# Moving phase, comparison and small work off VectorE in a four-stage residual kernel

## The diff under test

GpSimd computes the within-block phases (fV) in two parts, with VectorE's three passes gone; it also fills quant with the first code, and makes the length masks. The indirect gather moves behind that. The lora factors are loaded on ScalarE's queue, and the four lora products run between groups of x on TensorE, their evacuations between groups on ScalarE. The threshold comparison of each slot is done by ScalarE (Relu of the value minus the threshold) by quarters between the reversals, and VectorE's predicated copies go by quarters too. The first response product is issued before the last two groups of x. GpSimd's masked products wait for the finished weight, and VectorE's partial means come later.

```diff
@@ sync
             for g in range(NG):
                 sp.dma_start(xrows[:, g, :], x_rows[g]).then_inc(in_x[g], 16)
-                if g == 9:
-                    sp.dma_start(lb[:, :, :], ...)
-                    sp.dma_start(la[:, :], lora_A)...
@@ gpsimd
+            pool.wait_ge(S["init"], 1)
+            g.tensor_copy(quant[:, :, :]..., scodes[:, 0, :].unsqueeze(2).to_broadcast([P, 16, P])
+                          ).then_inc(S["init"], 1)
+            pool.wait_ge(S["par_chain"], TAU_STEPS)
+            for h0, h1 in FACTOR_PARTS:
+                hs = slice(h0, h1)
+                link(g.tensor_tensor(tV[:, hs, :], par[:, 3, hs].unsqueeze(2).to_broadcast([P, h1 - h0, RS]),
+                                     ramp[:, 0:RS].unsqueeze(1).to_broadcast([P, h1 - h0, RS]), ALU.mult))
+                link(g.tensor_scalar(fV[:, hs, :], tV[:, hs, :], phase[:, 0:1], ROUND, ALU.add, ALU.add))
+                link(g.tensor_scalar(fV[:, hs, :], fV[:, hs, :], ROUND, None, ALU.subtract))
+                g.tensor_tensor(fV[:, hs, :], fV[:, hs, :], tV[:, hs, :], ALU.subtract).then_inc(S["sinV_in"], 1)
+            pool.wait_ge(in_x[NG - 1], 16)
             pool.wait_ge(S["in_cond"], 16)
             g.indirect_dma_start(wsel[:, :], ...)
+            pool.wait_ge(S["in_len"], 32)
+            g.tensor_copy(lenf[:, :, :], leni[:, :, :]).then_inc(S["len_sb"], 1)
+            pool.wait_ge(S["len_sb"], 1)
+            for c in range(NC):
+                g.tensor_scalar(keep[:, c, :], ...)
+                last = g.tensor_scalar(mask2[:, c, :], ...)
+            last.then_inc(S["masks"], 1)
...
+            pool.wait_ge(S["weff"], 4)
+            pool.wait_ge(S["masks"], 1)
             for i in range(NPAIR):
                 pool.wait_ge(S["conv_used"], i + 1 if i < NPAIR - 1 else ALL_USED)
@@ scalar
+            act.dma_start(lb[:, :, :], lora_B.rearrange("(t p) r -> p t r", p=P)).then_inc(S["in_lb"], 16)
+            act.dma_start(la[:, :], lora_A).then_inc(S["in_la"], 16)
...
+            def sines_within(k):
+                h0, h1 = FACTOR_PARTS[k]
+                act.wait_ge(S["sinV_in"], k + 1)
+                a.activation(sV[:, h0:h1, :], fV[:, h0:h1, :], ACT.Sin, bias=phase_rad[:, 0:1], scale=-TWO_PI).then_inc(S["sin_done"], 1)
...
             x_evac(5)
+            act.wait_ge(S["lbT_done"], 1)
+            a.mul(lbT[:, :], psX[0][0:R, :], 0.5).then_inc(S["lbT_sb"], 1)
             square(6)
             x_evac(6)
             square(7)
+            sines_within(0)
             x_evac(7)
-            act.wait_ge(S["sinV_in"], 1)
-            for h0, h1 in FACTOR_PARTS:
-                a.activation(sV[:, h0:h1, :], ...)
             x_evac(8)
-            act.wait_ge(S["lbT_done"], 1)
-            a.mul(lbT[:, :], psX[0][0:R, :], 0.5).then_inc(S["lbT_sb"], 1)
-            for g in range(9, 14):
-                x_evac(g)
+            sines_within(1)
+            delta_evac(0)
+            x_evac(9)
+            delta_evac(1)
+            x_evac(10)
+            x_evac(11)
+            delta_evac(2)
+            x_evac(12)
+            delta_evac(3)
+            x_evac(13)
             kernels_out(0)
             x_evac(14)
             x_evac(15)
-            delta_evac(0)
-            delta_evac(1)
             kernels_out(1)
             kernels_out(2)
...
+            def beyond(j, t):
+                act.wait_ge(S["below_ready"], 1)
+                act.wait_ge(S["nrm_sb"], t + 1)
+                if j:
+                    act.wait_ge(S["overlaid"], 4 * (j - 1) + t + 1)
+                a.activation(msk[:, t, :].bitcast(F32), nrm[:, t, :], ACT.Relu, bias=below[:, j:j + 1]).then_inc(S["beyond"], 1)
...
-                    delta_evac(2)
-                    delta_evac(3)
                 else:
                     a.copy(toep[:, i % NSLOT, :, :], hank[:, i % NSLOT, :, ::-1]).then_inc(S["turned"], 1)
+
+                if i < 2 * FAST_SLOTS:
+                    beyond(i // 2, 2 * (i % 2))
+                    beyond(i // 2, 2 * (i % 2) + 1)
@@ vector
-            par_step(v.tensor_tensor, tV[:, :, :], ...)
-            par_step(v.tensor_scalar, fV[:, :, :], tV[:, :, :], phase[:, 0:1], ROUND, ALU.add, ALU.add)
-            v.scalar_tensor_tensor(fV[:, :, :], fV[:, :, :], ROUND, tV[:, :, :], ALU.subtract, ALU.subtract).then_inc(S["sinV_in"], 1)
...
-            for j in range(FAST_SLOTS):
-                link(v.tensor_scalar(msk[:, :, :], nrm[:, :, :], slots[:, 0, j:j + 1], None, ALU.is_gt))
-                link(v.copy_predicated(q4, m16, scodes[:, 1 + j, :].unsqueeze(2).to_broadcast([P, 16, P])))
-                for _ in range(MERGES[j] if j < len(MERGES) else 0):
-                    merge(merged)
-                    merged += 1
-                if j:
-                    for k in PARTS[j - 1:2 * j - 1]:
-                        mean_part(k)
+            def overlay(j, t):
+                dve.wait_ge(S["beyond"], 4 * j + t + 1)
+                v.copy_predicated(q4[:, 4 * t:4 * t + 4, :], m16[:, 4 * t:4 * t + 4, :],
+                                  scodes[:, 1 + j, 4 * t:4 * t + 4].unsqueeze(2).to_broadcast([P, 4, P])).then_inc(S["overlaid"], 1)
+            for t in range(4):
+                overlay(0, t)
+            merge(0)
+            for j in range(1, FAST_SLOTS):
+                overlay(j, 0)
+                overlay(j, 1)
+                merge(2 * j - 1)
+                overlay(j, 2)
+                overlay(j, 3)
+                merge(2 * j)
+            merged = 2 * FAST_SLOTS - 1
@@ tensor
-            for g in range(5, 8):
-                x_transposes(g)
             pe.wait_ge(S["in_lb"], 16)
             for t in range(4):
                 last = m.transpose(psX[0][0:R, t * P:(t + 1) * P], lb[:, t, :], ident[:, :])
             last.then_inc(S["lbT_done"], 1)
-            for g in range(8, 12):
+            for g in range(5, 9):
                 x_transposes(g)
+            delta(0)
+            x_transposes(9)
+            delta(1)
+            x_transposes(10)
+            x_transposes(11)
+            delta(2)
             pe.wait_ge(S["params"], 3)
             pe.wait_ge(S["pow_chain"], 1)
             param_transpose(0, psB[:, 0:H])
             param_transpose(1, psB[:, H:2 * H]).then_inc(S["params_T"], 1)
-            for g in range(12, NG):
-                x_transposes(g)
+            x_transposes(12)
+            delta(3)
+            x_transposes(13)
             impulse_response(0)
-            delta(0)
-            delta(1)
+            x_transposes(14)
+            x_transposes(15)
             pe.wait_ge(S["ksb_ready"], 1)
             impulse_response(1)
             impulse_response(2)
-            delta(2)
-            delta(3)
```

More of the change, by code:

```diff
@@ L23 @@
 K_PARTS = ((0, 8), (8, 16), (16, 32))
-MERGES = (2, 2, 2)
-PARTS = (0, 1, 2)
 TURN_WEFF, LOWER_WEFF = 11, 12
@@ L28 @@
 UPPER_LAG = 4
+TAU_STEPS = 25
 MATRICES = 10
@@ L129, in cond_resid_kernel @@
         n_int = sb("n_int", [P, 1], I32)
+        below = sb("below", [P, FAST_SLOTS])
         cur = sb("cur", [P, 3 + 16])
@@ L177, in cond_resid_kernel @@
             "xt_done slot_ready slot_done turned_first turned conv_done conv_used "
-            "nrm_sb init codes_ready weff wT_done mt_hi_sb mt_lo_sb masks own_ready slots_sb masked mean_part warm sel_eye shifts_ready g_hi_ready g_lo_ready hi_ready lo_ready ymean gsum_ready gmean_ready taps_ready chan gate_th gated y_hi_sb o_sb_act "
+            "nrm_sb init codes_ready weff wT_done mt_hi_sb mt_lo_sb masks own_ready len_sb below_ready beyond overlaid slots_sb masked mean_part warm sel_eye shifts_ready g_hi_ready g_lo_ready hi_ready lo_ready ymean gsum_ready gmean_ready taps_ready chan gate_th gated y_hi_sb o_sb_act "
             "y_done y_sb o_done o_sb").split()}
@@ L231, in _ @@
                 sp.dma_start(xrows[:, g, :], x_rows[g]).then_inc(in_x[g], 16)
-                if g == 9:
-                    sp.dma_start(lb[:, :, :], lora_B.rearrange("(t p) r -> p t r", p=P)).then_inc(S["in_lb"], 16)
-                    sp.dma_start(la[:, :], lora_A).then_inc(S["in_la"], 16)
             sp.dma_start(w_in[:, :, :], weight.rearrange("(t p) i -> p t i", p=P)).then_inc(S["in_w"], 16)
@@ L299, in _ @@
             g.tensor_scalar(d_one[:, :], dcol[:, :], 1.0, None, ALU.add).then_inc(S["d_one_ready"], 1)
+            pool.wait_ge(S["init"], 1)
+            g.tensor_copy(quant[:, :, :].rearrange("p t (g k) -> p (t g) k", k=P), scodes[:, 0, :].unsqueeze(2).to_broadcast([P, 16, P])
+                          ).then_inc(S["init"], 1)
[8 more added lines that the diff above has]
+            pool.wait_ge(in_x[NG - 1], 16)
             pool.wait_ge(S["in_cond"], 16)
@@ L304, in _ @@
                                  bass.IndirectOffsetOnAxis(ap=condi[:, 0:1].bitcast(U32), axis=0)).then_inc(S["sel_in"], 16)
+            pool.wait_ge(S["in_len"], 32)
+            g.tensor_copy(lenf[:, :, :], leni[:, :, :]).then_inc(S["len_sb"], 1)
+            pool.wait_ge(S["len_sb"], 1)
```

(74 more changed lines are left out.)

## What the kernel has to compute

```python
# 1: a long convolution over the 512 steps with a response K per channel, then a length mask
K = 2.0 * einsum('hn,hnl->hl', Ct, exp(dtA[:, :, None] * arange(512))).real
x = x + (irfft(rfft(x, 1024) * rfft(K, 1024)[None])[..., :512] + x * D[:, None]) * mask
# 2: a gate per channel: sigmoid of a 5-tap convolution over the channels' masked means
x = x + x * sigmoid(conv(mean(x, length)))[:, :, None]
# 3: a linear layer; weight + 0.5 * lora_B @ lora_A is scaled per group of 128,
#    quantized to the codebook by thresholds, and the lora product is added again
x = x + x @ (cb[searchsorted(thresholds, (weight + delta) / scale)] * scale + delta).T
# 4: a 32 x 32 matrix chosen by the condition of each batch row
x = x + einsum('bct,bcd->bdt', x, W[condition])
```

## Baseline

| what | before |
|---|---|
| median of three runs | 145.28 us |
| profiled execution's own time | 145.96 us |
| its span in the profile | 142.8 us |
| TensorE matmul busy | 123.2 us (86%) |
| VectorE busy | 110.7 us (78%) |
| ScalarE busy | 62.5 us (44%) |
| GpSimd busy | 28.9 us (20%) |
| first convolution matmul starts | 31.11 us |
| first weight-layer matmul starts | 80.78 us |

### One profiled run, no edit

How to read it: one execution, slowest core, us unless ns; L and a number is a source line. 1 busy time by engine, 2 the same in 40 slices (tenths; PEclk the granted TensorE clock), 3 DMA queues, 4 the chain that set the end, 5 groups by cost and what they waited for, 6 DMA issues and landing times.

```text
span 142.8 us, 2080 instructions
## 1 busy us (share of the span) xinstructions
PE 123.2 (86%) x705; PEld 105.0 (74%) x705; DVE 110.7 (78%) x250; ACT 62.5 (44%) x112; POOL 28.9 (20%) x39
## 2 busy tenths in 40 slices
PE   0396498969993999689999799999999999999991
PEld 0374485649982998689999688888888887888890
DVE  5899999919999999999757999869555555573351
ACT  0387995647503543639996700071111111111131
POOL 7400000005403644619833600000000000000000
PEclk9999959986997799999999999999999999999999
DMA  1899993198990597282700000000112111133313
GB/s 16 264 271 324 310 388 93 45 325 291 271 330 12 148 212 234 69 248 94 246 3 0 0 0 5 0 0 0 73 73 78 73 73 73 73 147 147 147 73 149
DMA packets 14379, 19.22 MB, mean 135 GB/s; under 512 B 5410, under 2 KB 5474, under 8 KB 14370
## 3 DMA queue, kind: packets, MB, share of 16 engines
q1 hardware_dynamic: 13024, 18.75, 40.2%
q0 software_dynamic: 80, 0.26, 0.8%
q10 hardware_dynamic: 1266, 0.09, 0.6%
HBM read 14.56 MB, written 4.54 MB: 134 GB/s over the span
## 4 chain that ended last, share of the span: by engine, by line
PE 53%; DVE 32%; DMA 7%; issue 3%; ACT 1%; SPq 1%; DVEq 0%
PE psC L1001 10%; PE psC L1004 10%; PE psC L1009 10%; PE psC L989 9%; DVE quant L775 6%; DVE msk L772 3%; DMA hank<-kpad 3%; DVE xT L750 3%; DVE pm L490 2%; DMA cb<-in_condB_codebook_dram 2%; DVE quant L802 2%; DVE nrm L708 2%; DMA kpad<-ksb 2%; PE psX L1025 1%; PE psX L1023 1%
## 5 line engine op out<-in xcount | busy, mean ns | idle before, releaser
L989 PE MATMUL psC<-xT,toep 128*128 128x256 f32 (+1 forms) x248 | 41.9, 330 | 5.9 <-DVE xT L750 4.7
L989 PEld LDWEIGHTS psC<-xT,toep 128*128 128x128 f32 x248 | 39.1, 203 | 8.7 <-DVE xT L750 5.3
L870 DVE SCALAR_TENSOR_TENSOR y_lo<-psC,gate,y_hi 128x512 fp32r<-128x512 f32 (+1 forms) x16 | 11.5, 716 | 18.3 <-ACT y_hi L471 18.3
L471 ACT ACTIVATE y_hi<-psC,gate 128x512 fp32r<-128x512 f32 (+1 forms) x16 | 10.3, 662 | 31.9 <-PE psC L1009 12.1
L1001 PE MATMUL psC<-mt_hi,x_hi 128*128 128x512 f32 (+1 forms) x64 | 21.8, 383 | 0.7 <-ACT x_hi L422 0.7
L1004 PE MATMUL psC<-mt_lo,x_hi 128*128 128x512 f32 (+1 forms) x64 | 21.9, 382 | 0.0
L908 PE MATMUL psC<-ident,xrows 128*128 128x128 f32 x64 | 12.1, 354 | 7.2 <-DMA xrows<-in_x_dram 7.2
L415 ACT CAST x_hi<-xT 128x512 fp32r<-128x512 f32 x15 | 9.2, 618 | 17.1 <-DVE xT L750 17.1
L450 ACT COPY toep<-hank 128x1024 f32<-128x1024 f32 x15 | 15.6, 1042 | 2.1 <-DMA hank<-kpad 1.2
L1009 PE MATMUL psC<-mt_hi,x_lo 128*128 128x512 f32 (+1 forms) x64 | 16.2, 380 | 0.0
L908 PEld LDWEIGHTS psC<-ident,xrows 128*128 128x128 f32 x64 | 9.7, 182 | 8.5 <-issue 5.9
(11 more groups left out here) (217 smaller groups left out, 169.5 us busy)
## 6 DMA issues: line engine op xcount, KB each, us to landing
hank<-kpad SPq DMA_DIRECT2D x15, 512.0 KB, 4.3
xrows<-in_x_dram SPq DMA_DIRECT2D x16, 256.0 KB, 7.1
out_dram<-osb SPq DMA_DIRECT2D x8, 256.0 KB, 2.1
out_dram<-quant SPq DMA_DIRECT2D x8, 256.0 KB, 2.0
w_in<-in_L_cond_weight_dram SPq DMA_DIRECT2D x1, 1024.0 KB, 9.3
hank<-kpad SPq DMA_DIRECT2D x2, 256.0 KB, 4.0
wsel_dram<-wsel SPq DMA_DIRECT2D x1, 256.0 KB, 5.5
wrows<-wsel_dram SPq DMA_DIRECT2D x4, 64.0 KB, 4.0
```

Source lines behind the costliest of these rows:

```text
L471: a.activation(y_hi[:, g % 4, part], y_bank(g, step)[:, part], ACT.Copy, scale=gate[:, g:g + 1]).then_inc(S["y_hi_sb"], 1)
L870: v.scalar_tensor_tensor(y_lo[:, g % 4, part], y_bank(g, step)[:, part], gate[:, g:g + 1], y_hi[:, g % 4, part].bitcast(F32), ALU.mult, AL ...
L989: last = m.matmul(conv_bank(i, j)[:, o:o + n], toep[:, i % NSLOT, j, d * P:(d + 1) * P], xh[:, 0:n // GB, :], start=(d == 0), stop=(d == N ...
```

## Measured

Slower: a run takes 2.2% more time than it did.

The kernel after the change took 148.38 us (median of four runs, 147.98 to 150.10), the kernel before 145.51 us in the same sessions. The ratio is 1.0218, with a 95% interval of 1.0126 to 1.0309: slower by about 2.9 us; whether by more than 2% the interval leaves open. The forecast was 142.6 us, a gain. One remark for reading the traces: the profiled execution after the change was the longest of its four, 150.10 us with a span of 147.5 us and a mean granted clock of 0.916, while the other three had spans of 145.4 to 145.6 us and clocks of 0.930 to 0.941.

A forecast was written before the change was run, and what follows sets the result against it. TensorE was taken as the limit in the convolutions, except where VectorE frees PSUM banks late; 145.3 - 5.7 + 3.3 = 142.9 us, less a few tenths for smaller merge waits, gave 142.6 us, range 139.5 to 146.0.

The forecast's parts named there:

- the price of the opening: Opening before the first convolution: first response copy at about 27 us instead of 23.70, about 3.3 us lost.
- ScalarE's queue behind the second sine: Opening: ScalarE waits for GpSimd's second part; sine about 0.9 us, nine copies at 0.5 us each precede the first response's copy.
- the third lora product: Opening, TensorE: stands ahead of the parameter transposes and also waits for ScalarE's queue; no separate size given.
- GpSimd's phases: Opening: four passes over 1,024 columns, start about 10.9 us, second part ready at 21.5 to 23 us, against about 17.7 on VectorE.
- the prediction's two rates: GpSimd phases: 1.18 us for 512 columns of two-operand work; 0.55 us for 128 columns of one-operand work.
- the sum: Convolutions: 2.7 + 1.5 + 1.5 = 5.7 us, nearly all of which should go.
- the waits of 2.71 and 1.50 us: Convolutions: TensorE waits while VectorE, busy with comparisons and predicated copies, frees a PSUM bank late; nearly all should go.
- The 1.5 us: Convolutions: 64 matmuls after the first wait take 11.57 us where four later pairs would take 10.1; nearly all should go.
- The work after the convolutions: Stage after the convolutions: claimed unchanged.
- The tail that was named: Opening: GpSimd, sharing memory access with VectorE, ends at 26 us; opening 7 us longer, 146.5 us; chance of slower overall 0.17.

## Afterwards

### Why the prediction was wrong

**The main cause.** The kernel became 2.9 us slower because the response that the convolutions need came late. In the profiled executions ScalarE copied its first part at 35.18 instead of 23.70 us and the first convolution started at 41.7 instead of 31.1 us, while the convolutions gave back 5.8 us (4.7 us more span in all; the profiled execution after the change had 2 us more span than the other three). Two things hold the response back: GpSimd's slow phases, behind which ScalarE's queue stands, and the lora products and groups of x that now stand ahead of two small parameter transposes in TensorE's queue. With the opening put back as it was (order, loads and phases) and all else of the change kept, the kernel took 140.97 us and the first response was copied at 23.92 us. With the phases back on VectorE and the new order kept, it was copied at 33.02 us, and four executions took 145.08 to 148.97 us (median 147.3). With the order and loads put back and the phases kept on GpSimd, it was copied at 30.88 us, and the kernel took 147.95 us. With both, as changed: 35.18 us and 148.38 us. So the order delays the first response by 9.1 us, the phases by 7.0 us, and both together by 11.3 us: they do not add up but lie side by side, and each alone makes most of the delay. Moving GpSimd's fill of quant alone changed nothing that could be measured (148.87 us).

**The step that failed: the price of the opening.** The prediction put the opening's loss at 3.3 us; 10.6 us were measured. It put ScalarE's queue behind the second sine and counted about 4.5 us of copies from there, which gave the first response at about 27 us; 35.18 us was measured. By its own count, with the phases ending at 25.96 us, it would have been about 31.4 us: so 4.4 of the 8.2 us missed are GpSimd's later end, and 3.8 us the work on TensorE that the count left out. It mentioned that the third lora product stands ahead of the parameter transposes, and gave it no price. In the trace, TensorE alone is the chain from that product to the response, 7.6 us (27.55 to 35.15 us). When only ScalarE's second sine was moved out of the way, the first response came 0.8 us earlier (34.40 us). When the third and fourth products were moved behind the first response, it was copied at 30.12 us, and the kernel took 144.26 us, 4.1 us less. With the phases back on VectorE, TensorE worked without a gap through products and x groups until 27.35 us, where the transposes had started at 19.57 us before the change.

**GpSimd's phases, right in kind, too small in size.** The prediction had GpSimd start them at 10.9 us and end at 21.5 to 23 us. They ran from 12.94 to 25.96 us. About 2 us are the start. With the fill of quant moved they started at 12.19 us, with the old order and loads as well at 11.38 us: VectorE stood still for 1.88 us beside the fill, and TensorE's first parameter transpose stands behind a group of x (it started at 11.51 instead of 9.84 us). The rest is the rate: 13.0 us for four passes over 1,024 columns, near the upper end, about 13.3 us, of what the prediction's two rates give. (Two one-operand passes at its 0.55 us for 128 columns are 8.8 us, not 8.6; and its own 21.5 to 23 us, with the sine and 4.5 us of copies, lead to 26.9 to 28.4 us, of which it took the lower end.) A one-operand pass over 768 columns took 2.87 and 2.14 us; VectorE had done 1,024 columns in 0.73 us. The Trainium skill (GPSIMD Engine Reference, section 4.1, Engine selection) calls one-input work on GpSimd roughly line-rate and two-input work about twice as slow as on VectorE. For the two-input passes this trace is near it: 1.52 and 2.09 us for 768 columns, where VectorE took 1.20 and 1.21 us for 1,024, are 1.7 and 2.3 times as much per column. For the one-input passes the trace differs from it, and the measurement decides: 2.87 us for 768 columns against VectorE's 0.73 us for 1,024 is 5.2 times as much per column.

**The price that was not seen: the clock.** The prediction gave TensorE's work in the opening no time of its own, and the old trace, from which it was worked out, has TensorE at 2.4 GHz from 22 to 30 us. After the change the granted clock is 0.50, 1.2 GHz, from 21 to 37 us. The clock fell after TensorE had stood idle for 2.48 us, waiting for the scaled lora factor that the first product needs. A product took 2.07 us; two had taken 1.98 us together. The 7.6 us that TensorE alone was the chain would at full speed be about half, 3.8 us, by this ratio: an estimate. The kernel before with nothing but the new order shows the size in its times: three executions with a mean clock of 0.988 or more took 144.02 to 145.50 us, as without the change (ratio 0.9978), and seven with 0.918 to 0.941 took 146.36 to 148.88 us. So on that kernel the new order cost time only together with the lower clock. No run set the clock by hand, so what decides between the two levels from one execution to the next stays open, and that the clock causes the difference is argued from the durations and not shown by a run. The Trainium skill (TensorE: Matmul & The Clock Gate, section "What's actually happening") says that "the default state is throttled, and activity releases the throttle", with two levels, 1.2 and 2.4 GHz. The stretches read here agree with the two levels (0.50 and 1.00). What releases it no run here tested; in this trace TensorE is busy for 4.00 of 4.00 us from 22 to 26 and again from 30 to 34 us, and the clock stays at 0.50.

**The convolutions: the sum came out, partly by luck.** The prediction added the waits of 2.71 and 1.50 us and 1.5 us by which the 64 matmuls behind the first wait were longer than four later pairs, 5.7 us in all; 5.8 us were measured (49.7 to 43.9 us). The waits went as forecast: TensorE's idle time in the convolutions fell from 5.4 to 0.7 us. The 1.5 us were no work of VectorE's: they are half of the 3.1 us, from 45.3 to about 48.4 us, in which those matmuls ran at half clock. After the change the convolutions still spend 6 us at half clock, against about 7 us before, so little of that term was gained. The 5.8 us are 4.7 us less idle time, 0.5 us of it in shorter waits, and 1.1 us less busy time. That they came to the forecast figure is luck: the kernel with the fill of quant moved, whose convolutions were at half clock for 3.5 us only, took 42.7 us for them, 7.0 us less than before. And the waits did not all go because the comparisons left VectorE. With the new order alone, and every comparison still on VectorE, the convolutions already took 45.2 us: by starting late, they find more of VectorE's work on the weight done. With the opening on time and the comparisons on ScalarE they took 45.7 us, and there the comparisons cost a wait of their own: 3.06 us, because ScalarE's first comparison waits for the thresholds with the next reversal behind it. So about 4 us belong to the comparisons, masks and late means together (they were not tested apart); what remains of the 5.8 us was hidden by the late start. The work after the convolutions was unchanged, as forecast (62.0 and 61.9 us).

**The tail that was named.** The strongest way to the other side was put at 146.5 us, by GpSimd ending at 26 us. It did end at 25.96 us, and the time was higher still: by the prediction's own count of copies the first response would then have come at about 31.4 us, and it came at 35.18 us, because the price of TensorE's queue was missing in that case too.

### What to carry to other kernels

When work is moved early into an in-order queue, price everything that will stand behind it on each engine, and not only the engine that got the work: here two small transposes, 0.42 us long, paid for three products and three groups ahead of them. Price it at the slower of TensorE's two clocks as well, if the new order makes TensorE wait anywhere before: here the clock was 0.50 for 16 us, from soon after a wait of 2.48 us. When two delays end at the same point, undo each alone and both together: here neither alone brought back more than 1.1 us of the median (up to about 2.8 us in the shorter executions), and both together 7.4 us. Before a longer duration is put down to another engine, look at the granted clock in that stretch.

### What the runs showed of the hardware

- GpSimd's copy of 128x2048 float32 values took 1.89 us and a VectorE operation over two columns beside it 1.88 us instead of 0.14 us. With the fill moved away the operation took 0.14 us again. During GpSimd's phases single VectorE operations on 32 rows grew as well, one from 0.27 to 1.55 us. The Trainium skill (GPSIMD Engine Reference, section 8, Key points) says that the two engines share their SBUF interfaces, with contention for VectorE operations in a two-port mode or with two SBUF inputs. Both of these have two inputs, and the trace agrees.
- GpSimd's one-operand pass over 768 float32 columns took 2.14 us with one arithmetic step and 2.87 us with two; its two-operand pass took 1.52 and 2.09 us.
- TensorE at 1.2 GHz though busy for all of a stretch: 0.50 from 22 to 26 us, with the engine busy for 4.00 of 4.00 us, on 512-column products and 128-column transposes. Why it stayed there is open.
- TensorE's convolution matmuls, 2.52 us for 16 at full clock, ran at 0.50 for about 3 us behind a wait of 2.71 us (45 to 48 us in the kernel before).
